# Two buffers more for the attention of the first batch, and a new merged order of the steps

## The chip, the cores and the metric

The kernel runs on one core of a Trainium2 chip. The metric is the time of one execution on the device in microseconds (us). In three runs the kernel before took 805.04 us in the median (802.39 to 805.25).

## The reference, cut to what matters

Four sequences (batches) of 512 tokens with 512 features pass through one decoder layer.

```python
x = x + attention(layernorm(x), Wq, bq, Wk, bk, Wv, bv, Wo, bo, R)
x = x + smooth_quant_experts(layernorm(x), side, ctx)
x = x + ffn(layernorm(x), lut, gate_idx, up_idx, down_idx)

def attention(h, ...):
    q, k, v = h @ Wq.T + bq, h @ Wk.T + bk, h @ Wv.T + bv   # 16, 8 and 8 heads of 32
    q, k = rotary(q), rotary(k)
    f = lambda a: concat(sin(p), cos(p)) / sqrt(32)         # p = (a / |a|) @ R.T
    kv = einsum("bhsf,bhsd->bsfd", f(k), v)                 # summed over the heads, token by token
    return einsum("bhsf,bsfd->bhsd", f(q), kv) @ Wo.T + bo

def ffn(h, ...):                                            # the weights are lut[idx], 16 entries
    a = silu(h @ lut[gate_idx].T) * (h @ lut[up_idx].T)
    return a @ lut[down_idx].T
```

## The kernel before

Every step of the work is a pair of a kind and a place, and every engine runs its part of the steps in one common order, which stands in the string MERGE (L51): each letter takes the next step of one stream. `e` is the decoding of the FFN's weights, once for all batches: 33 chunks, each of a `compact` (ACT makes half-width indices), four `onehot` groups (two comparisons on DVE at L738, two matmuls into the first half at L929), two `second` (eight matmuls at L941 from the same one-hots) and two `weight` copies on ACT (L593). Capital `A` to `D` prepare the attention of batch 0 to 3, `m` to `p` attend, `w` to `z` are the quantized experts and `f` to `i` the FFN. The first gate of the first FFN waits for all 33 chunks (L1058), so decoding is to be over by then. Each letter's stream is in order; how the streams are mixed was written out beforehand by a planner, and on each engine an instruction that waits holds up all behind it.

The attention takes a batch in four tiles of 128 tokens. Preparing a tile is five steps. `qkv` is 26 matmuls into two PSUM banks, and it waits until the tile before is evicted (L960). `evict` is three ACT copies: the squares of queries and keys (L607), queries and keys (L608), the values (L611). `length` sums the squares on DVE (L755, L757) and takes them to the power -0.5 on POOL (L512). `turned` multiplies by cosines on DVE (L760) and by sines on POOL (L520). `rot` adds them, scales and transposes on DVE into `qT` (L765 to L771). Attending is then `proj` on PE, which reads `qT` (L973, L974), `whole` on ACT (L614), `part` on DVE (L774), `sine` on ACT (L617), `score` on PE (L981), `masked` on DVE (L778), `mix` on PE (L990), `o_high` on ACT (L620) and `o_low` on DVE (L782); after four tiles come `wo` (the output projection) and `x1` (the residual).

The squares have no buffer of their own: they are written into `qT` (L239), and queries and keys always into the one `q`. So the eviction of a tile waits on ACT until the projection of the tile before has read `qT`:

```python
elif kind == "evict":
    act.wait_ge(qkv_ready, n)
    if n > 1:
        act.wait_ge(turn_ready, n - 1)
    nc.scalar.activation(sq, qk_psum, ACT.Square).then_inc(sq_ready, 1)
```

The projection itself waits until `o_low` of the tile before is done (L971), as both work in PSUM banks 2 and 3. The FFN's input `x3T` (L212), 8 KB of each partition, is written first by `u_split` (L645), after attention and experts of batch 0.

Of the kernel before, what the change touches and what calls it, by code (L numbers as in the profile page):

```python
# [7 lines left out]
F32 = mybir.dt.float32  # L8
# [24 lines left out]
WSCALE = 64.0  # L33
# [4 lines left out]
EPS_NORM = 1e-6  # L38
# [10 lines left out]
DOWN_PIECES = ((0, 4), (4, 8), (8, OC))  # L49

MERGE = (  # L51
    "AeeAAeeweeeeeAeeeeeeeAAAAAAAeeAeAeAAeeeeeAAAAeeeemeeeemeAemeeeeeeeeeAeeAmmmemmmAAemAeeemeAmeeemewmmemmAmAAmeme"
    "eeeAmeeeeeeemeeemeeAmememmeeeAeeeeeeeeeeAeeememeeeemmeeeemeemmeemmemeeeeemmmwmmemmeeemweeeeeewweeeeeeeeeeeeeeB"
    "eeeeeeeeBeBeeeeeeBewBBBBBBBweeweBeeeeewBweewBeeeweeeeeeweeBeeeeeeeeBeeBenwweeeBneeeeweeeeeeeenwwwneeweeeeeBeen"
    "BwewnwwnnwneBeBBneeeeBwwnwweewenwwwnwwnenwneeBwwBwBeeweeeeenewweeeeeeeeBnnneeeeewweBewwennwewnenBeeeneeeewewee"
    "neeeeeweeeewewweeeenweeBwewnwneeeeeeweeeeeeeeeenwwnenxeeenwnenwewenwwewwewnwnnwxnxwnnwwwnwnwwwwfxxxffxffffCfxf"
    "fxCfffCxxffxfxCCCCCCCffffCxfffffCCxfxxfffxfCCxxfxxxfxfxxCxxxCxxxxCfoofCoofffxfxofCofxfxxfofxxCofCfxfxxoofoCfxx"
    "oxxfofCCofofxxCxffooffoCffoCxxxxxffofCxoxffoofoxfxoCxfffooxCxxxxfxoxoxofxfxfoxxofxooxfxxxoyfoxxxyooooooooffyxy"
    "yfyfffDfyDgggyyDyggggDgyDDyDDDDDggyDgDygDDggggggygyggDDggpgggpyyygpgDyygggyDpgyypyDpygDyypyyppgyDyypyyDpDpygyg"
    "pyyyDggggpyyggDDgygypgpypgygpggypgypDgygDyggpgggpggyggygggygppyyygypDgygpgDygpyygyyyyggpyyyyppgygpgpzyyypgppyp"  # L60
    "ygyyygypygppppyggzgpphpzzhzzhhhhhhhzhhzhhhzhzzzhhhzhhhhzhhhhhzhhhhhzhhzhzzhzhhhzhzhhzhhzzzhzhhhzhhzzzzzhzzhzzz"
    "zzhzzhhhhhzhzhhhzzhzhhzzhzhzzhzhzhzhzhzzzzzhzzzhzzzzzzzzhhzhhhhzzzzhzzzzhhiiiiiiiiiiiiiiiiiiiiiiiiiiiiiiiiiiii"
    "iiiiiiiiiiiiiiiiiiiiiiiiiiiiiiiiiiiiiiiiiiiiiii")


# [98 lines left out]
def decoder_kernel(nc, xperm, xnat, side, sideT, ctx_w, ctxT, wqkv, bqkv, wo, bo, rmat, lut, gidx, uidx, didx,  # L164
                   cosN, sinN, mask, ident, rowsel, quarter, out):
    with ExitStack() as ctx:
        def sb(name, shape, dt):
            return ctx.enter_context(nc.sbuf_tensor(name, shape, dt))
# [32 lines left out]
        parity = sb("parity", [P, 1], F32)  # L201
        phalf = sb("phalf", [P, KD], F32)
        mhalf = sb("mhalf", [P, HQK], F32)
        rn = sb("rn", [P, HQK], F32)
        small = sb("small", [P, 64], F32)
        x1_stats = sb("x1_stats", [P, TILES, 6], F32)
        stats2, mv2, rstd2, nmr2 = ([sb(f"{n}{a}", [P, TILES] + w, F32) for a in "aq"] for n, w in
# [4 lines left out]
        x3T = sb("x3T", [P, 2, KD, S], F16)  # L212
# [23 lines left out]
        oT_h = carve(1024).bitcast(F16).rearrange("p (c r) -> p c r", c=4)  # L236
        oT_l = carve(1024).bitcast(F16).rearrange("p (c r) -> p c r", c=4)
        assert at[0] == 7168
        sq = qT  # L239

        dec = sb("dec", [P, 3 * 4 * DEC], F32)
        onehots = dec[:, 0:8 * DEC].bitcast(F16).rearrange("p (i v n) -> p i v n", i=RING, v=2)
# [244 lines left out]
        def _(pool):  # L487
# [4 lines left out]
            def step(kind, b, m):  # L492
# [11 lines left out]
                elif kind == "stats":  # L504
                    rsqrt_rows(0, b + 1)
                elif kind == "stats2":
                    rsqrt_rows(1, 2 * b + 1)
                elif kind == "stats3":
                    rsqrt_rows(1, 2 * b + 2)
                elif kind == "length":  # L510
                    pool.wait_ge(n2_ready, n)
                    nc.gpsimd.tensor_tensor(rn[:], rn[:], mhalf[:], ALU.pow).then_inc(rn_ready, 1)  # L512
                elif kind == "turned":
                    pool.wait_ge(q_ready, n)
                    if n == 1:
# [19 lines left out]
        def _(act):  # L535
# [31 lines left out]
            def step(kind, b, m):  # L567
# [98 lines left out]
        def _(dve):  # L666
# [44 lines left out]
            def step(kind, b, m):  # L711
# [38 lines left out]
                elif kind == "xsplit":  # L750
                    dve.wait_ge(xT_hi, KD * b + m + 1)
                    V.tensor_tensor(xnT[:, 1, m, :], fb[:, m, :], xnT[:, 0, m, :], ALU.subtract).then_inc(xT_lo, 1)
                elif kind == "length":
                    dve.wait_ge(sq_ready, n)
                    V.tensor_reduce(rn[:], heads(sq), AX.X, ALU.add).then_inc(sum_ready, 1)  # L755
                    dve.wait_ge(sum_ready, n)
                    V.tensor_scalar(rn[:], rn[:], (WSCALE * EPS_NORM) ** 2, None, ALU.max).then_inc(n2_ready, 1)  # L757
                elif kind == "turned":
                    dve.wait_ge(q_ready, n)
                    V.tensor_tensor(heads(qcos), heads(q), cos_sb[:, m, :].unsqueeze(1).broadcast_to([P, HQK, DH]),  # L760
                                    ALU.mult).then_inc(qcos_ready, 1)
                elif kind == "rot":
                    dve.wait_ge(qsin_ready, n)
# [384 lines left out]
```

## Time and profile before

| | before |
|---|---|
| median of 3 runs | 805.04 us (802.39 to 805.25) |
| the profiled execution's own time | 807.22 us |
| its span, first to last instruction | 805.4 us |
| PE busy | 738.9 us (92%) |
| DVE busy | 514.1 us (64%) |
| ACT busy | 325.7 us (40%) |
| POOL busy | 181.6 us (23%) |
| first gate matmul of the first FFN | at 305.1 us |

The span is what the profile sees; 1.8 us of the execution lie around it. Three stretches matter: up to 140 us batch 0's attention beside decoding; up to 305 us batch 0's experts and batch 1's attention beside the rest of the decoding; then four FFNs beside the other batches' attention and experts. An engine's idle time matters only in a stretch in which its work decides.

### The profile page before, as it was taken

The numbers are of one execution on the slowest core, as the hardware profiler recorded it, in microseconds if no ns is written. First come the engines' busy times: TensorE is split into PE (matmuls) and PEld (weight loads), VectorE is DVE, ScalarE is ACT, GpSimd is POOL, SyncE is SP. The second block draws the span as 40 slices with busy tenths as digits, with TensorE's granted clock in tenths as the row PEclk, the third lists the DMA queues.
The fourth block names the chain that finished last, engine by engine and source line by source line (L and its number), as shares of the span: only waits on it lengthen the run. The fifth ranks groups of instructions, "written<-read, shape, count | busy, mean of one in ns | idle before, by whom it ended". The sixth has DMA issues, their size and how long they took to land.

```text
span 805.4 us, 13053 instructions
## 1 busy us (share of the span) xinstructions
PE 738.9 (92%) x5400; PEld 358.0 (44%) x5400; DVE 514.1 (64%) x912; ACT 325.7 (40%) x502; POOL 181.6 (23%) x123
## 2 busy tenths in 40 slices
PE   2688979779997998999999899999999998999988
PEld 0334434243443454555555354555454454444433
DVE  5656676789899996867784568667745756521101
ACT  3655463765647844443322153324122332122200
POOL 1035300130333002154430123445002211012210
PEclk9999999999999999999999999999999999999999
DMA  9632235442423243120034420202152010410011
GB/s 281 176 74 73 53 92 158 131 112 72 118 67 93 98 154 110 58 68 9 16 103 167 161 59 11 66 11 62 71 156 93 1 53 27 148 36 1 0 50 56
DMA packets 71065, 67.32 MB, mean 84 GB/s; under 512 B 22681, under 2 KB 47770, under 8 KB 71006
## 3 DMA queue, kind: packets, MB, share of 16 engines
q1 hardware_dynamic: 71006, 66.49, 27.8%
q8 instruction: 42, 0.69, 0.4%
q14 instruction: 17, 0.14, 0.1%
HBM read 51.80 MB, written 14.68 MB: 83 GB/s over the span
## 4 chain that ended last, share of the span: by engine, by line
PE 74%; DVE 12%; issue 6%; ACT 3%; DMA 2%; POOL 1%; SPq 0%; POOLq 0%; DVEq 0%; ACTq 0%
PE cb L907 36%; PE fb L907 18%; DVE dec L738 5%; PE cb L929 4%; PE cb L941 3%; PE fb L974 2%; PE qb L1042 2%; PE fb L990 2%; PE fb L981 2%; DMA xa<-xperm 2%; PE qb L1024 1%; DVE statsa L743 1%; PE qb L912 1%; PE qb L1051 1%; PE fb L964 1%
## 5 line engine op out<-in xcount | busy, mean ns | idle before, releaser
L907 PE MATMUL cb<-down,hT 128*128 128x512 f16 (+1 forms) x462 | 106.9, 388 | 5.0 <-POOL hT L528 5.0
L929 PE MATMUL cb<-dec 128*128 128x512 f16 x264 | 76.4, 415 | 33.4 <-DVE dec L738 30.4
L512 POOL TENSOR_TENSOR rn<-rn,mhalf 128x24 f32<-128x24 f32 x16 | 71.9, 4495 | 143.1 <-DVE rn L757 142.8
L738 DVE TENSOR_SCALAR dec<-onehot_src 128x1024 f16<-128x1024 f16 x264 | 93.6, 427 | 10.1 <-PE cb L941 9.0
L907 PE MATMUL cb<-x3T,gate_h 128*128 128x512 f16 (+1 forms) x312 | 94.0, 383 | 5.4 <-DVE sil L892 3.5
L907 PE MATMUL cb<-x3T,up_h 128*128 128x512 f16 (+1 forms) x312 | 92.8, 379 | 0.0
L528 POOL TENSOR_TENSOR hT<-sil,hT 128x512 f16<-128x512 f32 (+1 forms) x44 | 53.1, 1208 | 169.7 <-ACT hT L565 169.7
L907 PE MATMUL fb<-wqkv_h,xnT 128*128 128x512 f16 x256 | 82.9, 385 | 0.0
L907 PEld LDWEIGHTS cb<-down,hT 128*128 128x128 f16 (+1 forms) x462 | 45.5, 100 | 60.2 <-POOL hT L528 5.7
L941 PE MATMUL cb<-dec 128*128 128x512 f16 x264 | 65.2, 387 | 3.8 <-ACT gate_l L593 3.8
L565 ACT ACTIVATE hT<-sil 128x512 f16<-128x512 f32 (+1 forms) x44 | 27.7, 629 | 85.7 <-DVE sil L887 85.7
L907 PE MATMUL cb<-x3T,gate_l 128*128 128x512 f16 (+1 forms) x156 | 59.9, 384 | 0.0
L907 PE MATMUL cb<-x3T,up_l 128*128 128x512 f16 (+1 forms) x156 | 59.1, 379 | 0.0
L887 DVE TENSOR_TENSOR sil<-sil,cb 128x512 f32<-128x512 f32 (+1 forms) x39 | 26.7, 683 | 50.3 <-PE cb L907 50.3
L929 PEld LDWEIGHTS cb<-dec 128*128 128x128 f16 x264 | 22.4, 102 | 76.4 <-DVE dec L738 46.0
L657 ACT ACTIVATE sil<-cb 128x512 f32<-128x512 f32 (+1 forms) x39 | 23.2, 594 | 73.4 <-PE cb L907 73.4
L490 POOL TENSOR_TENSOR rstdq<-rstdq,mhalf 128x4 f32<-128x4 f32 x8 | 8.2, 1021 | 192.0 <-DVE rstdq L704 192.0
L907 PE MATMUL fb<-wqkv_l,xnT 128*128 128x512 f16 x128 | 49.3, 385 | 0.0
L907 PEld LDWEIGHTS cb<-x3T,gate_h 128*128 128x128 f16 (+1 forms) x312 | 30.8, 101 | 39.7 <-issue 5.5
L907 PEld LDWEIGHTS cb<-x3T,up_h 128*128 128x128 f16 (+1 forms) x312 | 31.0, 101 | 34.2 <-issue 0.5
L941 PEld LDWEIGHTS cb<-dec 128*128 128x128 f16 x264 | 26.1, 100 | 36.4 <-ACT gate_h L593 5.0
L907 PE MATMUL fb<-wo_h,region 128*128 128x512 f16 x128 | 40.7, 379 | 0.0
(170 smaller groups left out, 1195.8 us busy)
## 6 DMA issues: line engine op xcount, KB each, us to landing
sil<-gidx SPq DMA_DIRECT2D x20, 256.0 KB, 3.9
dec<-uidx SPq DMA_DIRECT2D x20, 256.0 KB, 4.0
xa<-xperm SPq DMA_DIRECT2D x16, 256.0 KB, 4.7
xa<-xnat SPq DMA_DIRECT2D x4, 1024.0 KB, 6.2
x_dram<-xa SPq DMA_DIRECT2D x16, 256.0 KB, 2.7
sil<-x_dram SPq DMA_DIRECT2D x16, 256.0 KB, 2.8
out<-sil SPq DMA_DIRECT2D x16, 256.0 KB, 2.1
dec<-sideT SPq DMA_DIRECT2D x3, 1024.0 KB, 5.3
```

Source lines behind the costliest of these rows:

```text
L512: nc.gpsimd.tensor_tensor(rn[:], rn[:], mhalf[:], ALU.pow).then_inc(rn_ready, 1)
L528: nc.gpsimd.tensor_tensor(hT[0:M, 1, m, :], sil[0:M, m % 2, :], hT[0:M, 0, m, :], ALU.subtract).then_inc(h_lo, 1)
L565: nc.scalar.activation(hT[0:M, 0, u, :], sil[0:M, u % 2, :], ACT.Copy).then_inc(h_hi, 1)
L657: nc.scalar.activation(sil[0:M, m % 2, :], ffn_bank(b, 2 * m)[0:M], ACT.Silu, scale=1.0 / WSCALE).then_inc(silu_ready, 1)
L738: last = V.tensor_scalar(onehots[:, g % RING, v, :], onehot_src[:, b % 2, :], float(2 * (2 * m + v)), None, ALU.is_equal)
L887: V.tensor_tensor(sil[0:M, m % 2, :], sil[0:M, m % 2, :], ffn_bank(b, 2 * m + 1)[0:M], ALU.mult).then_inc(h_ready, 1)
L907: last = T.matmul(dst, a, b, start=start and n == 1, stop=stop and n == total)
L929: last = T.matmul(cb[:, 0, :], table[:, 2 * m + v, :], onehots[:, g % RING, v, 0:DEC], start=m + v == 0, stop=2 * m + v == PAIRS - 1)
L941: last = T.matmul(cb[:, 1, :], table[:, n, :], onehots[:, g % RING, v, DEC:2 * DEC], start=n == 0, stop=n == PAIRS - 1)
L974: last = T.matmul(turn_psum[:, lo:hi], rc_sb[:], qT[:, lo:hi], start=False, stop=True)
L981: last = T.matmul(score_psum[r, 64 * t:64 * t + 64], feat[r, 96 * t + 64:96 * t + 96], feat[r, 96 * t:96 * t + 64], start=True, stop=True)
L990: last = T.matmul(fb[r, 3, 64 * t:64 * t + 64], vrel[r, m % 2, t, :], am[r, 64 * t:64 * t + 64], start=True, stop=True)
```

## The change

It does two things. First, for batch 0 alone (`DEEP = 1`), the squares and the queries and keys of the odd tiles get places in `x3T`, which is free until the FFN, and `rn` (the lengths) is doubled. The eviction then waits until the squares of the tile before are summed and until the rotation of the tile before that has read its `q`. The other batches keep their buffers and their wait. Second, the whole string MERGE is written anew.

```diff
+DEEP = 1
-        rn = sb("rn", [P, HQK], F32)
+        rn2 = sb("rn2", [P, 2, HQK], F32)
-        q = carve(NQK)
+        q_one = carve(NQK)
-        sq = qT
+        spare = x3T[:].rearrange("p a k s -> p (a k s)").bitcast(F32)
+        sq_early, q_two = spare[:, 0:NQK], spare[:, NQK:2 * NQK]
+        def heads_of(b, m):
+            q = q_two if b < DEEP and m % 2 else q_one
+            return q, sq_early if b < DEEP else qT, rn2[:, m % 2, :]
...
                 elif kind == "evict":
+                    q, sq, _ = heads_of(b, m)
                     act.wait_ge(qkv_ready, n)
-                    if n > 1:
+                    if b >= DEEP:
                         act.wait_ge(turn_ready, n - 1)
+                    else:
+                        if n > 1:
+                            act.wait_ge(sum_ready, n - 1)
+                        if n > 2:
+                            act.wait_ge(rot_ready, n - 2)
...
                 elif kind == "u_split":
                     if m == 0 and b:
                         act.wait_ge(up_ready, OC * b)
+                    elif m == 0:
+                        act.wait_ge(sum_ready, TILES * DEEP)
+                        act.wait_ge(rot_ready, TILES * DEEP)
...
-    "AeeAAeeweeeeeAeeeeeeeAAAAAAAeeAeAeAAeeeeeAAAAeeeemeeeemeAemeeeeeeeeeAeeAmmmemmmAAemAeeemeAmeeemewmmemmAmAAmeme"
+    "AAeeAeeeeeeeAeeeeeeeeeeeeAAeeeeAAAAAAAeeeAeeeeeeAeeAAAAeeemAeeeeAAmmemeeemmwmmmAeAAmeeemAAemwmeemeemmmmwAAAee"
...
```

All instructions are the same in number and shape. In the order, these steps move. Chunk 2 of the decoding comes whole before the first `qkv`, where its first half came after it, and its copies on ACT before the splitting of the transposed input. The load of the transposed side input on SP, a step of the start before, comes after `masked` of tile 0; the load of the side input itself moves from between two `x1` to after `o_low` of tile 1. Tile 1's and tile 2's `length` come a chunk or a `part` earlier on DVE. Tile 3's eviction comes before `proj` of tile 2, where it came after the first half of chunk 6, and its `rot` after the one-hots of chunk 8, where it came after those of chunk 9. Chunk 9 stands behind `proj` of tile 3 instead of before it, and the projections `wo` begin after chunk 10 instead of after chunk 11. The experts' statistics of batch 0 come after the one-hots of chunk 13 instead of before them. Batch 1's first `qkv` comes after chunk 18 instead of 16. Scaling the experts' input (`scale_x`) comes after the decoding of chunk 18 instead of before its one-hots. Between the one-hots of chunk 19 and 20 DVE now has `whole_x`, `length`, `turned`, `scale_w`, `rot` and `round_w`; before, it had `rot`, `whole_x` and `scale_w` there. From the first FFN on, the same steps are mixed anew.

## Rows read from the trace of the kernel before

**Rows 1.** The page: the chain that ended last, share of the span by engine.

```profile
PE 74%; DVE 12%; issue 6%; ACT 3%; DMA 2%; POOL 1%; SPq 0%; POOLq 0%; DVEq 0%; ACTq 0%
```

**Rows 2.** Windows by stage: length, busy us and count by engine, granted clock, DMA.

```profile
35.00:140.00 105.00, 91.86 (x857) 42.32 (x856) 65.49 (x127) 53.48 (x77) 26.46 (x12) 0.95 0.33 85
140.00:305.00 165.00, 144.44 (x1149) 67.23 (x1146) 145.38 (x303) 106.87 (x164) 31.62 (x17) 0.97 0.39 111
305.00:720.00 415.00, 408.51 (x2984) 206.46 (x2985) 269.94 (x417) 133.92 (x220) 108.91 (x72) 0.99 0.22 69
720.00:805.00 85.00, 79.37 (x360) 35.81 (x357) 9.63 (x14) 12.09 (x20) 11.54 (x10) 0.98 0.08 25
```

**Rows 3.** Waits, 35 to 140 us: waiter, releaser, us in total, times, longest.

```profile
ACT region L614 <- PE fb L974: 10.1, 2, 7.5
...
ACT region L607 <- PE fb L974: 5.7, 1, 5.7
```

**Rows 4.** Timeline of ACT: start, us, instruction, idle before and releaser.

```profile
54.54 0.81 ACT L607 ACTIVATE region<-fb 128x768 f32<-128x768 f32 x1
...
73.28 0.81 ACT L607 ACTIVATE region<-fb 128x768 f32<-128x768 f32 x1 [5.74 <-PE fb L974]
...
92.72 0.81 ACT L607 ACTIVATE region<-fb 128x768 f32<-128x768 f32 x1
```

**Rows 5.** Timeline of PE: tile 0's and tile 3's qkv, chunks 10 and 11.

```profile
32.00 0.58 PE L964 MATMUL fb<-bias_h,ones 128*128 128x512 f16 x1 [2.88 <-DVE xnT L752]
...
87.73 0.38 PE L907 MATMUL fb<-wqkv_h,xnT 128*128 128x512 f16 x1
...
115.02 1.89 PE L929 MATMUL cb<-dec 128*128 128x512 f16 x8
...
119.59 0.61 PE L929 MATMUL cb<-dec 128*128 128x512 f16 x2
```

**Rows 6.** Timeline of DVE: steps of the tiles and one-hots between.

```profile
48.30 0.96 DVE L765 TENSOR_TENSOR region<-region 128x768 f32<-128x768 f32 x1 [5.99 <-POOL region L520]
...
50.35 0.98 DVE L771 STREAM_TRANSPOSE region<-region 128x768 f32<-128x768 f32 x1
...
59.82 0.95 DVE L755 TENSOR_REDUCE rn<-region 128x24 f32<-128x768 f32 x1
...
69.88 0.98 DVE L771 STREAM_TRANSPOSE region<-region 128x768 f32<-128x768 f32 x1
...
79.47 0.95 DVE L760 TENSOR_TENSOR region<-region,cos_sb 128x768 f32<-128x768 f32 x1
...
84.97 0.98 DVE L771 STREAM_TRANSPOSE region<-region 128x768 f32<-128x768 f32 x1
...
107.61 2.77 DVE L738 TENSOR_SCALAR dec<-onehot_src 128x1024 f16<-128x1024 f16 x8 [1.22 <-PE cb L941]
...
112.35 0.98 DVE L771 STREAM_TRANSPOSE region<-region 128x768 f32<-128x768 f32 x1
```

**Rows 7.** Timeline of POOL: the power of a length, the sines of two tiles.

```profile
61.06 4.80 POOL L512 TENSOR_TENSOR rn<-rn,mhalf 128x24 f32<-128x24 f32 x1 [12.79 <-DVE rn L757]
65.83 1.96 POOL L520 TENSOR_TENSOR region<-region,sin_sb 128x384 f32<-128x384 f32 x2
...
79.49 2.74 POOL L520 TENSOR_TENSOR region<-region,sin_sb 128x384 f32<-128x384 f32 x2
```

**Rows 8.** Windows on a gap of PE and the clock behind it.

```profile
177.10:181.50 4.40, 0.00 (x0) 0.00 (x0) 4.37 (x5) 2.33 (x3) 4.08 (x3) 1.00 0.19 48
182.12:185.53 3.41, 3.35 (x9) 1.09 (x9) 2.46 (x8) 0.56 (x1) 0.00 (x0) 0.50 0.16 41
```

**Rows 9.** Timeline of DVE: one-hots beside POOL's sines; scaling.

```profile
179.91 3.57 DVE L738 TENSOR_SCALAR dec<-onehot_src 128x1024 f16<-128x1024 f16 x8
...
192.58 2.28 DVE L833 TENSOR_TENSOR hT<-hT,qb 128x2048 f32<-128x2048 f32 x1
```

More of the change, by code:

```diff
@@ L51 @@
 MERGE = (
-    "AeeAAeeweeeeeAeeeeeeeAAAAAAAeeAeAeAAeeeeeAAAAeeeemeeeemeAemeeeeeeeeeAeeAmmmemmmAAemAeeemeAmeeemewmmemmAmAAmeme"
[L53 to L61, printed above, removed]
@@ L62 @@
-    "zzhzzhhhhhzhzhhhzzhzhhzzhzhzzhzhzhzhzhzzzzzhzzzhzzzzzzzzhhzhhhhzzzzhzzzzhhiiiiiiiiiiiiiiiiiiiiiiiiiiiiiiiiiiii"
+    "AAeeAeeeeeeeAeeeeeeeeeeeeAAeeeeAAAAAAAeeeAeeeeeeAeeAAAAeeemAeeeeAAmmemeeemmwmmmAeAAmeeeemAAemwmeemeemmmmwAAAee"
+    "emeAmememememeeeeeeeemeeAeeemeeeeAemmmeeeeemmeeeemeemmeemmemeeemeeeeeemeemmmeemmeeeeeeeeeemeeeeeeeeweewweeeeee"
+    "eeeeeeeBeeeeeBeeeBeeeeBweeweeeBeeeeweBeeeewBwBBBBweeeewBwBeeeeeeeeweBeBwBBwBneeeeBnewenwnennewBwwwnnenwBBneneB"
+    "eeeenweneeeeeeBenBweennnnwwwewewBBwBneneeeBBweeneewwwwwweweeneweeeweeweeeneweeweneneeeeneeeewwBeeeweweeeeewwen"
@@ new lines @@
+    "weneewnwweweeeeeeweweeeeeeeeewneneeeweweexewneeeennweeeweneweeeeeewenwwwwwwnnxennxnwwnnwwnxwwwwfxwxxffffxxxfff"
+    "CfxxffCfCfxfxfffCxCCCfCCCCxfxCfCfxxxCCxxxxxxxxxCffxCxxoCfoCxofoffoxxxooxfxoCxxCxCoCoxxfxxoCxoffffxfofxCfoffofx"
+    "oCxoofffCoxCfxoxfxxfCCoxxoxoxfxoxfxffffxxCofoofxxxxxxxffofooyffofffxfoxfxofxxoxoxoxyxooyooffooooyffyyDfffDffDy"
+    "fxffDyyDDDyDDDfDfyDDyDfyfyDDffDpfgpgyyyyyygDgpgggpgyyggpDggyyyygyyyygypyyygyypyyDypypDDpyggypDggDgyggggggpgpDp"
+    "gygggygypggggypDgpgyggpyggygyggyggypDygDypgDgDypgyppyypygypgpggggypDgypygppygygppyygppyzyppyyggppgpyyypyypgggy"
@@ L63 @@
+    "yypppggyzzzgggggzzgzggggzzzzggzhgzhhhzhhzhhhhhhhhzhhhhhhzhzzhzhzhhhzzzhhhzzzzzhhhzzzzzhzzzhzzhhzzzhhhhzzhhzhzh"
+    "hhhhzhhzhzhzhzhhzhzhhzhhhhzhhhzzzzzzzhzhhzzzzzhhzhhzhhzzhzhhzzhzhzhhzzzzhhiiiiiiiiiiiiiiiiiiiiiiiiiiiiiiiiiiii"
     "iiiiiiiiiiiiiiiiiiiiiiiiiiiiiiiiiiiiiiiiiiiiiii")
@@ L510, in step @@
                 elif kind == "length":
+                    _, _, rn = heads_of(b, m)
                     pool.wait_ge(n2_ready, n)
-                    nc.gpsimd.tensor_tensor(rn[:], rn[:], mhalf[:], ALU.pow).then_inc(rn_ready, 1)
+                    nc.gpsimd.tensor_tensor(rn, rn, mhalf[:], ALU.pow).then_inc(rn_ready, 1)
                 elif kind == "turned":
+                    q, _, _ = heads_of(b, m)
                     pool.wait_ge(q_ready, n)
@@ L753, in step @@
                 elif kind == "length":
+                    _, sq, rn = heads_of(b, m)
                     dve.wait_ge(sq_ready, n)
-                    V.tensor_reduce(rn[:], heads(sq), AX.X, ALU.add).then_inc(sum_ready, 1)
+                    V.tensor_reduce(rn, heads(sq), AX.X, ALU.add).then_inc(sum_ready, 1)
                     dve.wait_ge(sum_ready, n)
-                    V.tensor_scalar(rn[:], rn[:], (WSCALE * EPS_NORM) ** 2, None, ALU.max).then_inc(n2_ready, 1)
+                    V.tensor_scalar(rn, rn, (WSCALE * EPS_NORM) ** 2, None, ALU.max).then_inc(n2_ready, 1)
                 elif kind == "turned":
+                    q, _, _ = heads_of(b, m)
                     dve.wait_ge(q_ready, n)
@@ L762, in step @@
                 elif kind == "rot":
+                    _, _, rn = heads_of(b, m)
                     dve.wait_ge(qsin_ready, n)
@@ L767, in step @@
                     dve.wait_ge(rot_ready, n)
-                    V.tensor_tensor(heads(qcos), heads(qcos), rn[:].unsqueeze(2).broadcast_to([P, HQK, DH]),
+                    V.tensor_tensor(heads(qcos), heads(qcos), rn.unsqueeze(2).broadcast_to([P, HQK, DH]),
                                     ALU.mult).then_inc(qn_ready, 1)
```

## The prediction

> **What bounds the kernel now.** I read three views in this order. The page's chain of waits first: PE carries 74% of it, DVE 12% [rows 1], so the end is set by PE wherever PE is full. Then the windows by stage, for where it isn't [rows 2]: in the 415 us after the first FFN begins PE is idle for 6.5 us, and for 5.6 in the last 85; in 35 to 140 us it is idle for 13.1 of 105 though no engine is full there (DVE 65.5, ACT 53.5), and in 140 to 305 us for 20.6 of 165 beside a DVE that is busy 145.4. So the first stretch is bound by a chain of hand-overs, the second by DVE, the rest by PE. The change can earn only ahead of 305 us. As the same steps stand ahead of the first gate in both orders, what is won there moves the whole rest forward.
>
> The third view is the waits of the first stretch. ACT waits for the projection (L974) ahead of `whole`, 10.1 us, which stays, and 5.7 us ahead of an eviction [rows 3]. The timeline says where: tile 2's eviction starts at 73.28 after 5.74 us of idling; tile 1's stands at 54.54 and tile 3's at 92.72 without a wait of their own [rows 4], because the order had put them behind an instruction that waits for the same projection. Tile 3's `qkv` was complete at 88.11, 4.6 us before its eviction [rows 5].
>
> **The change part by part.** Terms are made against the profiled execution, 807.2 us (805.4 span and 1.8 around it). That is 2.2 above the median of 805.0; differences are carried over to the median.
>
> *Chunk 2 ahead of the first `qkv`.* PE had a gap of 2.88 us there, ended by the split input [rows 5]. Now a chunk's two halves stand in it (16 matmuls, eight take 1.89 us [rows 5]), and on ACT two copies of weights and a `compact` ahead of the first split. I place the first matmul of `qkv` at 35 instead of 32.0. Part comes back, as the chunk no longer stands behind it. Tile 0's transpose ended at 51.3 (50.35 + 0.98) [rows 6]; I place it 2.1 later, at 53.4. Bounds 0 to +3.5.
>
> *The eviction's wait gone.* The measure is the time from one tile's transpose to the next, 19.5, 15.1 and 27.4 us from 51.3 to 113.3, 62.0 in all [rows 6]. Tile 1's holds its eviction and length on top of tile 2's, because `length` ran at 59.82 behind one-hots and POOL's power (4.80 us) began only at 61.06 [rows 6, 7]. In the new order the eviction follows its `qkv`, `length` comes before `part`, and the 6.8 us of POOL (4.80 and 1.96) run beside proj, sine and score of the tile before; what is late next is `o_low`, after which `rot` may go. Tile 1 then looks like tile 2 today, less the about 1 us that tile 2 loses to the wait: 14.0. Tile 2: 14.2. Tile 3: 27.4 held four chunks; chunk 9 now stands behind (its neighbours begin 4.6 apart, 115.02 and 119.59 [rows 5]), and the eviction starts 4.6 earlier: 18.2. I take 18.8. A floor is DVE's own work in it, three times 2.77 of one-hots [rows 6], some 4 for length, turned, part and masked, and 3.0 for `rot` (48.30 to 51.33 [rows 6]), 15.3. Sum 47.0 for 62.0, so 15.0 less; with tile 0's 2.1 the last transpose is at 100.4, 12.9 earlier.
>
> *What is owed.* Chunk 9 comes after it: 12.9 - 4.6 = 8.3 remain. I placed ends against starts; some thirty hand-overs at 0.05 us (my estimate) take 1.5. Carried: -6.8. Bounds: -8.3, and 0 if tile 3 keeps its 27.4 less the one chunk.
>
> *Loads moved on SP.* The transposed side input (1 MB) leaves the start and goes behind tile 1's index loads and relayout; its reader `peak_w` stands after tile 1's `part`, over 10 us later. The side input's load now waits on SP for `peak_w`; behind it stand tile 3's relayout and index loads, all needed later. Taken at 0. If the first came late, DVE would stand still for at most its landing, some 5 us. The two waits added to `u_split` are for events 200 us old; 0.
>
> *140 to 305 us.* DVE's instructions are the same, so what counts is its 19.6 us of idling [rows 2]. For it: `scale_x` no longer stands ahead of chunk 18's one-hots, where PE stood still for 4.4 us and then worked 3.4 us at a granted clock of 0.50, so 1.2 instead of 2.4 GHz [rows 8]; that is up to 4.4 + 1.7 of PE, but PE isn't the bound there. Against it: between the one-hots of chunks 19 and 20 DVE now has 13 us of other work (two instructions of 2.28 for `scale_w` alone [rows 9]), during which PE has half a chunk and one `qkv`, 34 matmuls, 8 us at rows 5's 1.89 for eight. I take 0, bounds -6.1 and +6.
>
> *After 305 us.* Remixed. PE's idle time there is 12.1 us in all [rows 2]; I take 0, bounds -3 and +3.
>
> *POOL beside one-hots.* Today the sines of tiles 0 and 1 run while DVE waits; in the new order they fall beside one-hots. Where they did, a chunk's one-hots took 3.57 instead of 2.77 [rows 6, 9], and two sine products beside DVE's product of two inputs took 2.74 instead of 1.96 (DVE's stands at 79.47) [rows 6, 7]. I take one such loss, +0.8; bounds 0 and 4.8 (three tiles, both engines).
>
> The Trainium skill has a rule that speaks against the change here: SBUF — State Buffer, section "Who interferes with whom", says that GpSimd and a VectorE instruction in a mode that uses both ports, or with two inputs from SBUF, exclude each other for whole instructions. The 0.8 us agree with it. By the rule every overlap costs; it is the third rival below.
>
> Sum: -6.8 + 0.8 = -6.0. The profiled execution would be 801.2, the median **799.0**; its own range 795 to 803.
>
> **The rivals.** *More (795 or less).* All 8.3 arrive and the second stretch gives back some of its 6.1: 805.0 - 8.3 - 3 = 793.7. For it: PE's gap at 177 us has its cause removed. Against: DVE is 88% busy in that stretch, and its work is unchanged.
>
> *The eviction waits for something else (802).* `qkv` of the tile after next stands behind `mix` on PE, so the eviction may merely wait for its own `qkv`, and tile 3 is held by its three chunks as before. Only tile 1's 5.5 less (19.5 to 14.0) and tile 0's 2.1 more remain, about -3: 802. For it: DVE's one-hots fill tile 3. Against: 4.6 us between `qkv` and eviction there [rows 4, 5].
>
> *Lost at the port (803).* All overlaps of sines and one-hots cost: -6.8 + 4.8 = -2.0, so 803. For it: three long rows [rows 7, 9]. Against: DVE is idle for 39 of the first stretch's 105 us [rows 2], so much of a delay there falls into its waits.
>
> *Slower (810).* The string between chunks 19 and 20, and its like between 20 and 21 (length, `whole_w`, `part`, `masked`, `turned`, `o_low`, `rot` without one-hots), leave PE waiting 4 us each, with 1.7 us for the clock's lower level behind each, as after 177 us [rows 8], and DVE idles on POOL's 6.8 in both. Decoding then becomes the last to be ready at the first gate: 2 x 5.7 = 11.4 against 6.0, so 810. It decides from the point at which the two strings cost over 6 us of DVE. For it: `rot` stands behind power and sines there. Against: DVE has its own work in nearly all that time.
>
> **How the numbers follow.** Forecast 0.48, more 0.15, other wait 0.12, port 0.13, slower 0.12. About 0.5% (4.0 us) is what a measurement can tell from no change: faster is under 801.0, slower over 809.1. Faster: three quarters of the forecast, 0.36, all of more, 0.15, and a quarter of the two that end at 802 to 803, 0.06: 0.57. Slower: 0.08 of its rival's 0.12 and 0.04 of the other cases, 0.12. Same: the rest, 0.31. The range of 791 to 808 leaves out a tenth on either side.
>
> **What would show it.** Right: in the changed profile the evictions of tiles 1 to 3 start within 2 us of their `qkv`; no wait of the square for L974 is left before 140 us; the last transpose of batch 0 lies near 100 us; the first gate of the first FFN near 299 instead of 305.1; and the time from that gate to the end is 500 us as today. Wrong: the first gate near 305 with batch 0's attention done early (DVE or decoding took it back), or a gate at 299 and a longer rest.

## The result: 1.1% slower, and the profile after

The changed kernel takes 814.61 us (median of six runs, 809.95 to 816.12); the kernel before takes 805.07 in the six runs beside it. The ratio is 1.0109, 95% interval 1.0081 to 1.0137, and 1.0118 (1.0087 to 1.0149) in a repeat. The prediction was 799.0 with a range up to 808: wrong in sign, and the result lies outside the range.

The profiled execution took 809.95 us, the shortest of the six; its span is 808.1. In the repeat the profiled execution took 813.38 with a span of 811.6. The profiled execution before (807.22 us) was longer than any of the six runs beside it. So the spans differ by 2.7 us (6.2 in the repeat) where the medians differ by 9.5: the traces show where the time goes, the medians how much it is. Where the difference matters, both profiles are named.

The changed kernel's chain that ended last, which answers to [rows 1]:

```profile
PE 63%; DVE 13%; issue 9%; DMA 7%; ACT 4%; POOL 3%; SPq 1%; POOLq 0%; DVEq 0%; ACTq 0%
```

PE carried 74% of the chain and now carries 63%; DMA went from 2% to 7%. Something other than PE now decides for longer. Most of that lies behind the first gate: with the new order up to the gate and the old one behind it (an experiment below), PE carries 73% and DMA 3%. The windows by stage, with the columns of [rows 2], say where:

```profile
35.00:140.00 105.00, 93.33 (x879) 43.22 (x877) 72.50 (x150) 58.31 (x85) 27.62 (x13) 0.98 0.45 107
140.00:305.00 165.00, 137.21 (x1123) 65.37 (x1121) 138.14 (x287) 103.05 (x158) 32.93 (x17) 0.96 0.40 108
305.00:720.00 415.00, 403.36 (x2964) 202.95 (x2963) 267.14 (x409) 131.96 (x216) 104.74 (x70) 1.00 0.22 69
720.00:808.00 88.00, 81.75 (x378) 37.32 (x376) 10.33 (x15) 12.91 (x21) 12.70 (x11) 1.00 0.07 24
```

Up to 140 us more is done than before: DVE 72.5 us for 65.5, ACT 58.3 for 53.5. From 140 to 305 less is done: PE 137.2 for 144.4, DVE 138.1 for 145.4. DVE idles 26.9 us there, not 19.6, in the stretch that was said to be bound by DVE. From 305 to 720 PE idles 11.6 us instead of 6.5.

The same in dates, read from the traces (us). The third column ends DVE's work on batch 0's attention; the last runs from the first gate to the last `y` of batch 3.

| | last transpose ends | last `x1` of batch 0 | first gate | gate to end |
|---|---|---|---|---|
| before | 113.3 | 139.9 | 305.1 | 497.8 |
| changed | 101.8 | 132.3 | 304.0 | 501.6 |
| changed, repeat | 102.8 | 133.3 | 306.9 | 502.2 |

So in the first profile 7.6 us were won by 140 us, 1.1 of them were left at the first gate, and 3.8 were lost behind it. In the repeat 6.6 were won, the gate came 1.8 us later than before, and 4.4 more were lost behind it.

**The first stretch came as predicted.** The four transposes of batch 0 on DVE, answering to those of [rows 6]:

```profile
52.58 0.98 DVE L791 STREAM_TRANSPOSE region<-region 128x768 f32<-128x768 f32 x1
...
67.29 0.98 DVE L791 STREAM_TRANSPOSE region<-region 128x768 f32<-128x768 f32 x1
...
81.48 0.98 DVE L791 STREAM_TRANSPOSE region<-region 128x768 f32<-128x768 f32 x1
...
100.81 0.98 DVE L791 STREAM_TRANSPOSE region<-region 128x768 f32<-128x768 f32 x1
```

Tile 0's ends at 53.56 (predicted 53.4), and the intervals are 14.7, 14.2 and 19.3 us (predicted 14.0, 14.2 and 18.8). ACT's waits from 35 to 140 us, answering to [rows 3]:

```profile
ACT up_h L601 <- PE cb L961: 13.1, 4, 6.1
ACT x3T L621 <- PE fb L927: 12.7, 3, 5.1
...
ACT region L628 <- PE fb L994: 4.0, 3, 1.6
```

No square waits for the projection any more (that would be L621 behind L994). Its three waits are for its own `qkv`. `whole` (L628) waits 4.0 us instead of 10.1; the prediction had expected that wait to stay.

### The profile page after: what moved, and what is told of

It is laid out like the page before. It is cut to its first block, busy times and chain, and to the rows that moved or that the text cites. A ratio compares the mean times of both kernels' runs of the same rounds, so it can differ in the third digit from the quotient of the medians.

```text
span 808.1 us, 13055 instructions
## 1 busy us (share of the span) xinstructions
PE 732.0 (91%) x5400; PEld 356.2 (44%) x5400; DVE 511.2 (63%) x912; ACT 327.0 (40%) x502; POOL 181.1 (22%) x123
## 4 chain that ended last, share of the span: by engine, by line
PE 63%; DVE 13%; issue 9%; DMA 7%; ACT 4%; POOL 3%; SPq 1%; POOLq 0%; DVEq 0%; ACTq 0%
PE cb L927 31%; PE fb L927 15%; PE cb L949 3%; DVE dec L755 3%; PE fb L994 2%; PE cb L961 2%; PE qb L1062 2%; DMA xa<-xperm 2%; PE fb L1001 2%; DMA dec<-x_dram 1%; PE fb L1010 1%; DMA vscr<-region 1%; POOL rn L519 1%; DVE region L788 1%; DVE region L785 1%
## 5 line engine op out<-in xcount | busy, mean ns | idle before, releaser
L927 PE MATMUL cb<-down,hT 128*128 128x512 f16 (+1 forms) x462 | 101.9, 379 | 4.0 <-POOL hT L536 2.7
L949 PE MATMUL cb<-dec 128*128 128x512 f16 x264 | 72.5, 405 | 33.2 <-DVE dec L755 29.9
L961 PE MATMUL cb<-dec 128*128 128x512 f16 x264 | 66.1, 392 | 3.7 <-ACT gate_l L601 3.7
```

What stands on the lines that cost most here:

```text
L927: last = T.matmul(dst, a, b, start=start and n == 1, stop=stop and n == total)
L949: last = T.matmul(cb[:, 0, :], table[:, 2 * m + v, :], onehots[:, g % RING, v, 0:DEC], start=m + v == 0, stop=2 * m + v == PAIRS - 1)
L961: last = T.matmul(cb[:, 1, :], table[:, n, :], onehots[:, g % RING, v, DEC:2 * DEC], start=n == 0, stop=n == PAIRS - 1)
```

## The experiments

The theory after the result: the buffers and the first part of the order give what was forecast, and the rest of the new order takes it back, ahead of the gate and behind it. The rivals: the buffers or the first stretch cost something themselves; or the runs differ by the clock alone. As the order is one string of letters, two orders can be joined at a step up to which both have issued the same set of steps. Letters are counted from the start of MERGE; the first gate is step 535 or 536. Each diff shows the first line that changes.

**The changed kernel again.**

> The changed kernel once more, for a second profile beside runs of the kernel before. Its first profile took 809.95 us, the shortest of six runs with a median of 814.61, at a granted clock of 0.987; the runs over 814 had 0.971 to 0.979. Theory A, the lead of the first stretch is taken back before the first FFN: the first gate starts near 304 in any profile, and a profile of 814 has it near 308. Theory B, the remixed steps after the first gate are what is longer: gate near 304 and 510 us behind it. Median 814, 1.1% over before, by both.

814.12 us, ratio 1.0118 (1.0087 to 1.0149). The slowdown repeats. The clock is not the same in every run, though. The window 145.8 to 149.4 us of the changed kernel, and then of the repeat:

```profile
145.80:149.40 3.60, 2.32 (x11) 0.88 (x9) 3.09 (x9) 3.35 (x6) 0.00 (x0) 1.00 0.68 225
```

```profile
145.80:149.40 3.60, 3.60 (x11) 1.29 (x10) 2.33 (x4) 2.53 (x5) 0.00 (x0) 0.53 0.76 256
```

PE is busy for 2.32 us at the 2.4 GHz level in the one and for 3.60, nearly all at 1.2, in the other, for eleven matmuls in each. But the clock alone doesn't make the slowdown: at the same mean granted clock of 0.979 runs of the changed kernel took 813.85 to 815.63 us and runs of the kernel before 804.27 to 809.90, and at 0.987 it is 809.95 against 800.24 to 803.76.

**Buffers alone, and order alone.** The changed code with the old order (diff against the changed kernel):

```diff
-    "AAeeAeeeeeeeAeeeeeeeeeeeeAAeeeeAAAAAAAeeeAeeeeeeAeeAAAAeeemAeeeeAAmmemeeemmwmmmAeAAmeeeemAAemwmeemeemmmmwAAAee"
+    "AeeAAeeweeeeeAeeeeeeeAAAAAAAeeAeAeAAeeeeeAAAAeeeemeeeemeAemeeeeeeeeeAeeAmmmemmmAAemAeeemeAmeeemewmmemmAmAAmeme"
...
```

> The two buffers and the new waits with the old order of the steps. In the old order tile 1's and tile 3's evictions stand behind an instruction on ACT that waits for the same projection, so only tile 2's can start earlier, by 1.7 us. Theory that the order alone makes the loss: 803.5 to 805.5, the same as before. Rival, the new buffers themselves cost (POOL and DVE shut each other out): 808 or more.

802.06 us, ratio 0.9959 (0.9936 to 0.9981). And the code of before with the new order (diff against the kernel before):

```diff
-    "AeeAAeeweeeeeAeeeeeeeAAAAAAAeeAeAeAAeeeeeAAAAeeeemeeeemeAemeeeeeeeeeAeeAmmmemmmAAemAeeemeAmeeemewmmemmAmAAmeme"
+    "AAeeAeeeeeeeAeeeeeeeeeeeeAAeeeeAAAAAAAeeeAeeeeeeAeeAAAAeeemAeeeeAAmmemeeemmwmmmAeAAmeeeemAAemwmeemeemmmmwAAAee"
...
```

> The new order of the steps with the old buffers and the old wait. If the buffers are what brings the lead of the first stretch (last transpose of batch 0 at 101.8 instead of 113.3), it is smaller here: tile 1's eviction waits for the projection that ends at 56.5 (it would start near 53), tile 3's for the one that ends at 86.8 (near 84), so 5 to 6 us later at the last transpose, and 816 to 820 in the median. Rival, the order alone brings the lead: 814 as with both.

821.58 us, ratio 1.0209 (1.018 to 1.0238). The buffers cost nothing; they gain 0.4% in the old order and 0.9% in the new one (1.0209 against 1.0118). Both times lie outside what was expected (803.5 to 805.5, and 816 to 820), as the buffers did more than the expectations had allowed: batch 0's last transpose ends at 109.5 us with them alone (113.3 before), and at 110.1 without them in the new order (101.8 with them). The order is what loses. ACT's waits from 35 to 140 us in the kernel with the order alone:

```profile
ACT region L607 <- PE fb L974: 18.2, 3, 9.2
```

Without the buffers the new order puts the square first and lets it wait three times for the projection, 18.2 us, against 5.7 in the old order [rows 3]: this order needs its buffers.

**New order up to a point, then old.** Three joins (diffs against the changed kernel): after 232 steps, after 297 (chunk 20's one-hots), and at the first gate.

```diff
-    "eeeeeeeBeeeeeBeeeBeeeeBweeweeeBeeeeweBeeeewBwBBBBweeeewBwBeeeeeeeeweBeBwBBwBneeeeBnewenwnennewBwwwnnenwBBneneB"
+    "eeeeeeeBeeeeBBeeeBewBBBBBBBweeweBeeeeewBweewBeeeweeeeeeweeBeeeeeeeeBeeBenwweeeBneeeeweeeeeeeenwwwneeweeeeeBeen"
...
```

> Both buffers, the new order up to chunk 16's index step (the first 232 steps: all of batch 0's attention), the old order from there to the end. Theory A, the order of the stretch between batch 0's attention and the first gate is what takes the lead back: the lead of some 7 us at the last x1 of batch 0 stays, first gate near 298 to 300, median 797 to 800. Rival, that stretch is bound by DVE and by decoding, which take back any lead of the attention, whatever the order: gate near 302, median 802 to 804 as with the buffers alone.

```diff
-    "eeeeeeeBeeeeeBeeeBeeeeBweeweeeBeeeeweBeeeewBwBBBBweeeewBwBeeeeeeeeweBeBwBBwBneeeeBnewenwnennewBwwwnnenwBBneneB"
+    "eeeeeeeBeeeeeBeeeBeeeeBweeweeeBeeeeweBeeeewBwBBBBweeeewBwBeeeeeeeeweBeBwBBwBneeeneeeeeeeeeeeenwwwneeweeeeeBeen"
...
```

> Both buffers, the new order up to ahead of chunk 20's one-hots (297 steps), the old one from there. The new order led by 8 to 10 us at chunk 19 and by nothing at chunk 23. If what is lost is lost in the new order's string between chunks 20 and 23 (length, part, masked, turned, o_low, rot without one-hots, and the wait for the context's load): 797 to 801. If it is lost between chunks 16 and 20 (the string ahead of chunk 20 and PE's gap of 3.5 us there): 806 to 809, as with the whole of the new order ahead of the FFN.

```diff
-    "weneewnwweweeeeeeweweeeeeeeeewneneeeweweexewneeeennweeeweneweeeeeewenwwwwwwnnxennxnwwnnwwnxwwwwfxwxxffffxxxfff"
+    "weneewnwweweeeeeeweweeeeeeeeewneneeeweweexewneeeennweeeweneweeeeeewenwwwwwwnnxennxnwwnnwwnxwwwwwfxxffxffffCfxf"
...
```

> Both buffers, the new order up to the first gate of the first FFN, and from there the remaining steps in the old order. Theory B (the remix after the gate costs 4 us or more): the rest from the first gate to the end is 500 us as before, median 805 to 808. Theory A alone: 812 to 815, as changed.

Measured, with the repeat of the changed kernel beside them:

| new up to | us | ratio and interval | first gate | gate to end |
|---|---|---|---|---|
| step 232 | 800.55 | 0.9936 [0.9914, 0.9957] | 298.0 | 498.0 |
| step 297 | 799.63 | 0.9921 [0.989, 0.9952] | 299.1 | 495.3 |
| step 535, the gate | 808.94 | 1.0054 [1.0031, 1.0077] | 307.2 | 498.4 |
| all (repeat) | 814.12 | 1.0118 [1.0087, 1.0149] | 306.9 | 502.2 |

Up to step 297 the new order gives 0.8%. Steps 298 to 534 take back 8.1 us of the gate. The mix behind the gate takes another 0.6%. The version new to step 297 beats both kernels; from the one new to step 232 it can't be told apart.

**Old order to the gate, new behind it**, the other half of the same question.

```diff
-    "AAeeAeeeeeeeAeeeeeeeeeeeeAAeeeeAAAAAAAeeeAeeeeeeAeeAAAAeeemAeeeeAAmmemeeemmwmmmAeAAmeeeemAAemwmeemeemmmmwAAAee"
+    "AeeAAeeweeeeeAeeeeeeeAAAAAAAeeAeAeAAeeeeeAAAAeeeemeeeemeAemeeeeeeeeeAeeAmmmemmmAAemAeeemeAmeeemewmmemmAmAAmeme"
...
```

> Both buffers, the old order up to the first gate, the new one from there. If the two losses add (5 us behind the gate whatever stands ahead of it): 802.1 + 5 = 807. If the loss behind the gate came from how the new order ends ahead of it (DVE late at the experts of batch 1): 802 to 804.

811.78 us, ratio 1.0069 (1.0043 to 1.0095). Its counterpart is the changed code with the old order throughout, 0.9959: the new mix behind the gate costs 0.0110, or 8.9 us, there, and the time from gate to end is 508.0 us for 498.8. That is more than either expectation (807, or 802 to 804); it loses with an early gate as with a late one. PE's waits in the 275 us behind the gate, first of the changed kernel, then of the one that is new up to the gate and old behind it:

```profile
PE fb L993 <- DVE region L791: 2.8, 2, 1.6
PE fb L984 <- DVE xnT L769: 1.9, 1, 1.9
PE cb L927 <- DVE x3T L902: 1.4, 1, 1.4
PE cb L927 <- DVE sil L912: 1.1, 1, 1.1
PE fb L970 <- ACT xa L563: 0.9, 1, 0.9
PE fb L993 <- DVE region L802: 0.7, 1, 0.7
```

```profile
PE cb L927 <- DVE sil L912: 3.0, 1, 3.0
PE cb L927 <- DVE x3T L902: 1.4, 1, 1.4
PE qb L1062 <- issue: 0.5, 3, 0.2
```

The old mix has 4.9 us of waits in three rows. The new one has six rows that add to 8.8, and smaller ones behind them: PE reaches `proj` (L993) before DVE's transposes, and `qkv` (L984) before the split input.

DVE in turn waits for loads there. The wait of `peak_w` (L817) for the transposed context of batches 1 to 3, from 305 us to the end, in the same two kernels:

```profile
DVE small L817 <- DMA dec<-ctxT: 9.7, 3, 4.0
```

```profile
DVE small L817 <- DMA dec<-ctxT: 0.2, 1, 0.2
```

Over all loads DVE waits 29.7 us for transfers in the one and 9.7 in the other. No run moves these loads, so how much of the loss behind the gate they make is not shown.

**The context's load off SP's queue.** Between 200 and 240 us DVE's longest wait is for a transfer. Waits of DVE from 190 to 240 us in the changed kernel:

```profile
DVE small L817 <- DMA hT<-ctxT: 3.9, 1, 3.9
DVE region L802 <- ACT region L634: 3.2, 2, 2.1
DVE region L798 <- PE fb L1001: 2.1, 1, 2.1
DVE hT L885 <- ACT hT L656: 2.0, 2, 1.5
DVE region L794 <- ACT region L628: 1.2, 1, 1.2
```

`peak_w` (L817) waits for the transposed context of batch 0. SP's queue in the same trace (start, length, instruction):

```profile
208.94 1.80 SPq L424 DMA_DIRECT2D vscr<-region  x4
213.97 0.34 SPq L429 DMA_DIRECT2D region<-vscr  x1
214.35 1.26 SPq L391 DMA_DIRECT2D dec<-didx  x2
215.66 0.59 SPq L463 DMA_DIRECT2D hT<-ctxT  x1
```

and the PE instruction whose semaphore the load waits for:

```profile
208.81 0.61 PE L1044 MATMUL qb<-id,w_ints 128*128 128x128 bf16 x8
```

The load could go at 209.4. It goes at 215.66, behind a relayout of batch 1 whose second half waits for its first, and behind an index load. SP's wait for that relayout:

```profile
SPq L429 <- DMA vscr<-region: 3.2, 1, 3.2
```

In the kernel before, the load was issued at 213.67 and `peak_w` ran at 224.05 without a wait. So the load goes 2.0 us later now, and DVE is ready for it 6.7 us earlier, at 217.4. The Trainium skill (DMA: Bandwidth & Descriptors, section "Anatomy of one DMA — SWDGE (gpsimd) path") says that DMA engines do not wait on semaphores, and that any such wait happens on the issuing sequencer before dispatch. The section is on loads that GpSimd issues; the trace agrees for this one on SP's queue, where 3.2 of the 6.2 us are the wait above. The edit issues this one load from ACT:

```diff
-                elif kind == "w_copy" and m == 1:
+                elif kind == "w_copy" and m == 1 and b:
+                    if b == 1 and m == 1:
+                        act.wait_ge(wqT_ready, pair(0, 1))
+                        nc.scalar.dma_start(quant[0].wT[1], ctxT[0].rearrange("(k p) s -> p k s", p=P)).then_inc(wT_in, 16)
```

> The changed kernel, but the load of batch 0's transposed context is issued on ACT's queue, behind the sine of batch 1's tile 1 (near 210.5), instead of on SP behind the relayout of tile 2 (near 215.7). If SP's queue makes DVE's wait of 3.8 us at peak_w: that wait is gone, and the median falls by 2 to 4 us, 810.5 to 812.5. Rival, rot of tile 2 waits for POOL's power and sines there anyway (they end at 219.3), so less than 2 us: 813 to 814.5.

810.34 us, ratio 1.0053 (1.0027 to 1.008), where all else is the changed kernel (1.0118). ACT's queue in this kernel, and `peak_w` on DVE behind it:

```profile
212.64 0.43 ACTq L634 DMA_DIRECT2D hT<-ctxT  x1
```

```profile
219.85 0.69 DVE L805 TENSOR_TENSOR region<-fb,region 128x512 f16<-128x512 f32 x1 [2.11 <-ACT region L637]
220.46 1.21 DVE L820 TENSOR_REDUCE small<-hT 128x2 f32<-128x1024 f32 x1
```

The wait is gone. From the start of chunk 22's one-hots to chunk 23's it is 14.0 us here, against 17.6 in the changed kernel and 17.5 in its repeat. The gate comes at 303.3, against 304.0 and 306.9. So the load's place in SP's queue was worth 3.6 us by these rows, and 5.2 by the ratios, which are good to some 3 us.

**Old order in a part of the middle, or right behind the gate.** To narrow it down further: steps 298 to 400 old; the same with the old mix behind the gate; steps 535 to 650 old.

```diff
-    "eeeeeeeBeeeeeBeeeBeeeeBweeweeeBeeeeweBeeeewBwBBBBweeeewBwBeeeeeeeeweBeBwBBwBneeeeBnewenwnennewBwwwnnenwBBneneB"
+    "eeeeeeeBeeeeeBeeeBeeeeBweeweeeBeeeeweBeeeewBwBBBBweeeewBwBeeeeeeeeweBeBwBBwBneeeneeeeeeeeeeeenwwwneeweeeeeBeen"
...
```

> The changed kernel with only the steps from chunk 20's one-hots to chunk 24 (297 to 400) in the old order. In the trace of the changed kernel DVE is busy 28.0 us in 200 to 240 us, before 35.2. If the whole loss ahead of the gate lies in these steps: the first gate near 299 and the ratio to before about 1.2% less 0.8%, that is 1.003 to 1.005. If the steps from chunk 24 to the gate lose as well: ratio 1.007 or more, gate near 303.

```diff
-    "eeeeeeeBeeeeeBeeeBeeeeBweeweeeBeeeeweBeeeewBwBBBBweeeewBwBeeeeeeeeweBeBwBBwBneeeeBnewenwnennewBwwwnnenwBBneneB"
+    "eeeeeeeBeeeeeBeeeBeeeeBweeweeeBeeeeweBeeeewBwBBBBweeeewBwBeeeeeeeeweBeBwBBwBneeeneeeeeeeeeeeenwwwneeweeeeeBeen"
...
```

> Both buffers; the new order to chunk 20, the old one to chunk 24, the new one to the first gate, the old one from there. Both places of loss replaced. If they are all there is: 0.6 to 0.9% faster than before, as with the old order from chunk 20 on (ratio 0.9921). If the steps from chunk 24 to the gate lose: 0.996 to 0.999.

```diff
-    "weneewnwweweeeeeeweweeeeeeeeewneneeeweweexewneeeennweeeweneweeeeeewenwwwwwwnnxennxnwwnnwwnxwwwwfxwxxffffxxxfff"
+    "weneewnwweweeeeeeweweeeeeeeeewneneeeweweexewneeeennweeeweneweeeeeewenwwwwwwnnxennxnwwnnwwnxwwwwwfxxffxffffCfxf"
...
```

> The changed kernel with only the steps from the first gate to step 650 (the first third of batch 1's experts and batch 2's attention beside the first FFN) in the old order, the new order ahead of it and behind it. PE's waits in the changed trace behind the gate lie mostly here (qkv and proj of batch 2, the turns of batch 1's experts, from 326 to 351 us). If these make the 5 us behind the gate: ratio 1.005 to 1.007. If they are spread over the whole rest (proj at 409 and 562): 1.009 to 1.011.

815.0 us, 1.0106 (1.007 to 1.0142); 809.3, 1.0051 (1.0028 to 1.0074); 819.39, 1.0165 (1.013 to 1.0201). None shows the gain that an old part should bring. The joins have their own cost. DVE behind the join at step 400 of the first of the three:

```profile
240.27 0.95 DVE L773 TENSOR_REDUCE rn<-region 128x24 f32<-128x768 f32 x1 [3.95 <-ACT region L621]
```

and PE's waits behind the gate in the last:

```profile
PE qb L932 <- DVE small L846: 2.8, 1, 2.8
PE qb L932 <- ACT dec L650: 2.6, 1, 2.6
```

`length` of the last tile waits 3.95 us there, and 2.8 and 2.6 us appear behind the join at 650. As the joins cost by themselves, these three runs say nothing on which part of the middle loses, though the first came out as expected if the steps behind 400 lose as well (1.007 or more).

**Do the losses add, and are the strings to blame?** The load on ACT's queue with the old mix behind the gate (diff against the kernel with the load on ACT):

```diff
-    "weneewnwweweeeeeeweweeeeeeeeewneneeeweweexewneeeennweeeweneweeeeeewenwwwwwwnnxennxnwwnnwwnxwwwwfxwxxffffxxxfff"
+    "weneewnwweweeeeeeweweeeeeeeeewneneeeweweexewneeeennweeeweneweeeeeewenwwwwwwnnxennxnwwnnwwnxwwwwwfxxffxffffCfxf"
...
```

> The new order to the first gate, the old one behind it, and the load of the context's transpose for batch 0 issued on ACT's queue instead of SP's, at the sine of batch 1's tile 1. If the load's wait (3.8 us of DVE) and the remix behind the gate are two separate losses, their effects add: 1.0054 less 0.0055 to 0.0065, so a ratio of 0.999 to 1.000, the first gate near 303.5, and the gate to the end 498. If they overlap (the later gate hid part of the remix), the ratio stays at 1.003 or above.

804.85 us, ratio 1.0014 (0.9992 to 1.0035). Moving the load took 0.0065 off the changed kernel and takes 0.0040 off the one with the old mix; had the losses simply added, 0.9989 would stand here. Given the intervals, both that and a small overlap remain possible. The gate came at 300.5, earlier than expected. Then the same with chunk 21's one-hots moved into the string of other DVE work:

```diff
-    "eeeeeeeBeeeeeBeeeBeeeeBweeweeeBeeeeweBeeeewBwBBBBweeeewBwBeeeeeeeeweBeBwBBwBneeeeBnewenwnennewBwwwnnenwBBneneB"
+    "eeeeeeeBeeeeeBeeeBeeeeBweeweeeBeeeeweBeeeewBwBBBBweeeewBwBeeeeeeeeweBeBwBBwBneeeeBneweneeeeeeewnnnwBwwwnnnwBBn"
...
```

> As e12_context_on_act_old_ffn, but chunk 21's one-hots (and the compact step of chunk 22, which must stand ahead) are moved into the string of DVE work behind batch 1's part 0, ahead of its sine, score and masked; no step is left out. If the strings without one-hots starve PE and cost the rest of the loss ahead of the gate, the gate comes 2 to 3 us earlier (near 301), PE's busy time between 200 and 240 us rises towards the 38.7 us of e6_new_to_chunk20, and the ratio is near 0.9965. If the rest is lost elsewhere, the gate is within 0.7 us of e12_context_on_act_old_ffn's and the ratio the same.

806.79 us, ratio 1.0029 (1.0015 to 1.0043), the gate at 304.1: not faster, and neither of the two expectations. DVE's next `part` in this kernel, and then in the one without the move, with the one-hots ahead of it:

```profile
210.91 0.95 DVE L797 SCALAR_TENSOR_TENSOR region<-region,fb 128x768 f32<-128x768 f32 x1 [3.88 <-ACT region L628]
```

```profile
203.61 2.73 DVE L758 TENSOR_SCALAR dec<-onehot_src 128x1024 f16<-128x1024 f16 x8
207.57 0.95 DVE L797 SCALAR_TENSOR_TENSOR region<-region,fb 128x768 f32<-128x768 f32 x1 [1.23 <-ACT region L628]
```

From the end of `rot` to this `part` it is 3.88 us in both, in which the projection and `whole` run. Without the move, chunk 21's one-hots fill 2.73 of them; with it they stand empty. Where the one-hots went, `score` came behind chunk 21's matmuls on PE, and what hangs on it moved too: from the start of chunk 20's one-hots to chunk 22's it is 21.8 us instead of 20.1. (Of the 3.6 us between the two gates, 1.1 stand ahead of chunk 20 already, where the two kernels are alike.) The edit emptied one gap to fill another, so it fails as a cure, and it does not test whether the gaps are the cause; that stays as read from the traces.

## Why the prediction was wrong

In ratios of the medians: new up to step 297, 0.9921, is -6.4 us; from there to the gate, 1.0054 less 0.9921, +10.7; behind the gate, 1.0118 less 1.0054, +5.1. They add to the measured 9.5 because each is a difference of neighbouring kernels, so the sum checks nothing. The intervals are 0.0023 to 0.0031 on either side, so each difference is good to some 3 us. Of the signs of being wrong that the prediction gave, both came: a first gate near 305 us although batch 0's attention was done early, and a longer rest behind it.

**Right: the terms of the first stretch.** Tile 0 and the three intervals fit within 0.7 us each. The last transpose is 11.5 us earlier instead of 12.9; 7.6 are carried at the last `x1` (6.6 in the repeat), where -6.8 and +0.8 were written down; the 1.5 us for hand-overs in that sum rested on no row, and no run shows them apart. The two kernels that have this part and the old rest give -5.2 and -6.4 us for a forecast of -6.0, with the gate at 298.0 and 299.1 for a forecast of 299. The "other wait" rival is half true, as the evictions wait for their own `qkv`, but tile 3 was not held as before (19.3 for 27.4).

**Right: one loss at the port.** DVE's one-hots of a chunk beside POOL's work in the changed kernel, and POOL's rows there:

```profile
91.30 3.57 DVE L755 TENSOR_SCALAR dec<-onehot_src 128x1024 f16<-128x1024 f16 x8
...
96.07 2.78 DVE L755 TENSOR_SCALAR dec<-onehot_src 128x1024 f16<-128x1024 f16 x8 [0.34 <-PE cb L961]
```

```profile
90.39 2.18 POOL L528 TENSOR_TENSOR region<-x3T,sin_sb 128x384 f32<-128x384 f32 x2
```

The other seven chunks' one-hots between 50 and 135 us that stand in one group of eight take 2.73 to 2.78 us; the one beside the sines takes 3.57, so 0.8 more, as priced. The sines of tiles 1 and 2 ran at 62.14 and 76.84 while DVE waited, where the prediction had seen them beside one-hots. So "lost at the port" falls: one such row, not three. (Of the three long rows that it counted before, [rows 7, 9] show two.) The rule cited in the prediction (the Trainium skill, SBUF — State Buffer, "Who interferes with whom") agrees with the one row.

**Wrong: "Loads moved on SP. Taken at 0."** The two loads that were named caused no wait: no row of DVE's waits from 35 us to the first gate has one of them as its releaser. A third load of batch 0, the transposed context, which the term left out, met a changed queue: 3.9 us of DVE's standing still, and 3 to 5 us of the time. Behind the gate the same load waits in the other batches, by the rows above.

**Wrong: "140 to 305 us. I take 0, bounds -6.1 and +6."** It cost 10.7 us by the medians. The string that the term named against, between the one-hots of chunks 19 and 20, cost nothing: it lies ahead of step 297, and from the start of chunk 16's one-hots to chunk 20's it is 39.1 us in the changed kernel and 39.0 before. The loss begins behind it, with the string between chunks 20 and 21, which only the "slower" rival named. That rival's end did not come either: the last to be ready at the first gate is DVE's split of the FFN's input (`x3T`, L902, in PE's rows above), not the decoding. Besides the load's wait, DVE waits from 190 to 240 us for steps within the strings, in the rows above: `o_low` 3.2, `masked` 2.1, `hidden` 2.0, `part` 1.2. From the start of chunk 20's one-hots to the first gate, with the columns of [rows 2], first the changed kernel, then the one with the load on ACT and the old mix, then the one that is new up to step 297:

```profile
188.57:304.03 115.46, 99.38 (x948) 48.15 (x947) 96.55 (x207) 68.77 (x107) 24.07 (x12) 0.96 0.36 102
```

```profile
188.88:300.47 111.59, 98.88 (x944) 48.41 (x947) 96.49 (x207) 67.73 (x105) 24.06 (x12) 0.96 0.37 106
```

```profile
191.31:299.11 107.80, 98.65 (x943) 48.11 (x946) 97.34 (x203) 67.50 (x105) 21.87 (x11) 0.96 0.38 109
```

DVE is busy for some 97 us in each. What differs is its idling, 18.9, 15.1 and 10.5 us, and with it the length: 3.9 us for the load and 3.8 for the rest. In the repeat of the changed kernel this stretch takes 117.4 us; the granted clock from 227.6 to 231.0 is 0.53 there, against 1.00 in the first profile. Windows of 20 us, first of the changed kernel, then of the one that is new up to step 297, show how the engines take turns:

```profile
200.00:220.00 20.00, 20.00 (x218) 10.26 (x216) 13.42 (x27) 12.50 (x19) 6.73 (x3) 1.00 0.35 93
220.00:240.00 20.00, 13.07 (x55) 5.13 (x52) 16.59 (x32) 8.05 (x14) 6.92 (x3) 0.96 0.35 91
```

```profile
200.00:220.00 20.00, 19.88 (x228) 10.56 (x227) 16.36 (x32) 13.02 (x19) 8.99 (x4) 1.00 0.41 111
220.00:240.00 20.00, 18.83 (x204) 9.26 (x204) 18.24 (x37) 10.38 (x19) 4.01 (x3) 1.00 0.25 64
```

In the changed kernel PE is full for 20 us (20.00) while DVE waits (13.42), and then PE starves (13.07) while DVE catches up. In the other both are busy in both windows. A part comes back later, as steps were brought forward: from the start of chunk 20's one-hots to chunk 23's it is 37.7 us against 22.3, from there to chunk 32's 55.6 against 63.2. That the load costs was shown by moving it. That the other waits of the strings make the rest is read from these rows; the one attempt to fill them emptied another gap, so it stays open whether another place for the one-hots would save it. By medians the rest is larger, 0.0093 or 7.5 us, but the profiled execution with the load on ACT and the old mix was the shortest of its twelve, so the clock may hold a part, and 7.5 is good to some 3 us itself.

**Wrong: "After 305 us. Remixed. [...] I take 0, bounds -3 and +3."** It cost 5.1 us behind the whole new order, 8.9 behind the old one and 3.1 with the load on ACT (1.0053 against 1.0014). PE's waits in the first 275 us of it went from 4.9 us to 11.4, all rows counted, and DVE's waits for loads grew with them, by the rows above. PE's 12.1 us of idling were all that a new mix could win, and nothing in the term bounded what it could lose, so symmetric bounds had no ground.

The chances carried the same fault. The forecast's 0.48 rested on the first stretch, where the argument was made; a loss in the two stages behind got 0.12, though the prediction itself had named two strings of DVE work without one-hots there, and a mix written anew for 500 us.

## What to carry to other kernels

Where an order is rewritten as a whole, the stage that the change is about is the small part: each later stage needs its own sum, for each engine and each issuing queue, and a full stage has little to win and much to lose. A join of the two orders at a step that both have reached prices a stage in one run, and may give the better kernel (here new to chunk 20, then old: 0.9921); joins at points where the streams differ in progress cost by themselves. A load behind another stream's waits on one queue is late by those waits, so ask of every load what stands ahead of it, not only who reads it.

## What the runs showed of the hardware

One program's time went with its mean granted clock. Of the six runs of the changed kernel the one at 0.987 took 809.95 us and the one at 0.971 took 815.72. Half-level stretches are not tied to the program's text: the window at 145.8 us stands at 1.00 in one profile of the changed kernel and at 0.53 in another. A gap of PE ahead of such a stretch, in the changed kernel:

```profile
234.02:237.79 3.77, 0.01 (x1) 0.00 (x0) 3.28 (x7) 2.50 (x4) 3.11 (x3) 1.00 0.09 30
238.50:241.90 3.40, 3.40 (x9) 1.01 (x10) 3.40 (x6) 0.62 (x2) 0.00 (x0) 0.50 0.47 131
```

It is the pair of [rows 8] at another place: PE idle for 3.8 us, then 3.4 us at 1.2 GHz. So a comparison of two single profiles of this kernel is uncertain by some 3 us (spans 808.1 and 811.6 for one program), and the sums above rest on medians of joined kernels and on lengths of single stretches, not on whole spans.
